# Carrying residual and choice weight in the routed rows of a mixture-of-experts kernel

### What does this kernel compute?

```python
x = x + tanh(g_xattn[0]) * xattn(layernorm(x), ctx, Wq, Wkv, Wout, bout)
# ffn, on xs = layernorm(x):
weights, sel = top_k(xs @ Wg, 2)
weights = softmax(weights, axis=1)
h = relu(einsum('td,edf->etf', xs, W1) + b1[:, None, :])
out_e = einsum('etf,efd->etd', h, W2) + b2[:, None, :]
out = einsum('tk,tkd->td', weights, out_e[sel, tok[:, None]])
x = x + tanh(g_ffn[0]) * out
```

### What was edited?

A routed row grows from 129 to 258 words: the normalised row, the residual (zeros in the second copy, written once at the start), the weight of the choice, and the row number. `x1` is kept in these rows only. ScalarE takes the exponential and VectorE the weight of each batch before its rows are scattered. Each result is read from PSUM with its bias and then, in a second operation, multiplied by its weight and added to the residual part of its row. At the end one addition a batch combines the two results. The buffer for them lies in that of the first expert weights.

```diff
-ROWW = D + 1
+ROWW = 2 * D + 2
+        def x1(b):
+            return rows[:, b % 2, 0, :, D:2 * D]
...
-                    pe.wait_ge(y_done, j - 1)
+                    pe.wait_ge(y_read, j - 1)
...
+            def odds(b):
+                act.wait_ge(gap_done, b + 1)
+                act.activation(bt(odd, b), bt(gap, b), ACT.Exp).then_inc(odd_done, 1)
...
                 if after:
                     take_recip(p)
+                if p >= 1:
+                    odds(p - 1)
...
-                if j == STEP["weights"]:
-                    act.wait_ge(counts_done, 1)
-                    act.activation(wts[:, 0, :], gap[:], ACT.Exp).then_inc(exp_w, 1)
+                if j == STEP["odds"]:
+                    odds(b)
...
-                    last = act.activation(second[:, n, :], yy[:, b, t, D:2 * D], ACT.Copy, scale=wts[:, 3, n:n + 1])
-                last.then_inc(second_done, 1)
...
+            def rate(b):
+                dve.wait_ge(odd_done, b + 1)
+                do(dve.tensor_scalar(part[:, 0, :], bt(odd, b), 1.0, None, ALU.add))
+                do(dve.reciprocal(part[:, 1, :], part[:, 0, :]))
+                do(dve.tensor_scalar(rows[:, b % 2, 0, :, 2 * D], part[:, 1, :], tg[:, 1:2], None, ALU.mult))
+                dve.tensor_tensor(rows[:, b % 2, 1, :, 2 * D], rows[:, b % 2, 0, :, 2 * D], bt(odd, b), ALU.mult).then_inc(rated, 1)
...
                 if after:
                     invert(p)
                     attend(p)
+                if p >= 1:
+                    rate(p - 1)
...
                 if after:
                     route(p)
+                    if b == B - 1:
+                        rate(p)
                     place(p)
...
-                dve.tensor_tensor(yt[:, r, :].unsqueeze(1), y_ps[j % 2].unsqueeze(1), b2_bc[:, ds(ex, 1), :], ALU.add).then_inc(y_done, 1)
+                dve.tensor_tensor(y_now[:, j % 2:j % 2 + 1, :], y_ps[j % 2].unsqueeze(1), b2_bc[:, ds(ex, 1), :], ALU.add).then_inc(y_read, 1)
+                dve.wait_ge(y_read, j + 1)
+                dve.scalar_tensor_tensor(yt[:, r, :], y_now[:, j % 2, :], xg[:, r, 2 * D:2 * D + 1], xg[:, r, D:2 * D], ALU.mult, ALU.add).then_inc(y_done, 1)
...
                 if j == STEP["place"]:
+                    rate(b)
                     place(b)
...
-                if j == STEP["weights"]:
-                    dve.wait_ge(exp_w, 1)
-                    do(dve.tensor_scalar(wts[:, 1, :], wts[:, 0, :], 1.0, None, ALU.add))
...
-                for t in range(T):
-                    n = T * b + t
-                    last = dve.scalar_tensor_tensor(acc[:, n, :], yy[:, b, t, 0:D], wts[:, 2, n:n + 1], x1[:, n, :], ALU.mult, ALU.add)
-                do(last)
-                dve.wait_ge(second_done, b + 1)
-                dve.tensor_tensor(res[:, T * b:T * b + T, :], acc[:, T * b:T * b + T, :], second[:, T * b:T * b + T, :], ALU.add).then_inc(res_done, 1)
+                dve.tensor_tensor(bt(res, b), yy[:, b, :, 0:D], yy[:, b, :, D:2 * D], ALU.add).then_inc(res_done, 1)
...
+                pool.wait_ge(rated, b + 1)
+                pool.wait_ge(set_p, 4)
```

More of the change, by code:

```diff
@@ L38 @@
 STEP = {"spread": 0, "project": 1, "residual": 3, "root": 4, "norm2": 4, "xs": 5, "logits": 6, "table2": 5, "used2": 6, "route": 8, "rank": 8, "place": 9,
-        "count": 9, "counts": 11, "table3": 12, "weights": 18, "send": 7}
+        "count": 9, "counts": 11, "table3": 12, "odds": 8, "send": 7}
 RA, RB = 0.703952253, 2.38924456
@@ L90, in constants @@
     ids = (2 * token + np.arange(2)[None, None, :, None]).reshape(P, -1)
-    pad = np.concatenate([np.zeros((P, D)), np.full((P, 1), NOWHERE)], 1)
+    pad = np.concatenate([np.zeros((P, ROWW - 1)), np.full((P, 1), NOWHERE)], 1)
     return c, np.concatenate([bits, ids, pad], 1).astype(np.int32)
@@ L133, in flamingo @@
         xb = sb("xb", [P, TILES, D])
-        x1 = sb("x1", [P, TILES, D])
         ctx_sb = sb("ctx_sb", [KEYS, B, D])
@@ L165, in flamingo @@
         gap = sb("gap", [P, TILES])
-        wts = sb("wts", [P, 4, TILES])
+        odd, part = sb("odd", [P, TILES]), sb("part", [P, 2, T])
         tb = sb("tb", [P, 4, E])
@@ L177, in flamingo @@
         yt = sb("yt", [P, R, D])
-        yy = sb("yy", [P, B, T, 2 * D])
-        acc, res, second = xb, x_sb, xn
+        y_now = sb("y_now", [P, 2, D])
+        yy = w1_sb[:].rearrange("p e f -> p (e f)")[:, 0:TILES * 2 * D].rearrange("p (b t k) -> p b t k", b=B, t=T)
+        res = x_sb
         ring = pb("ring", [P, BANKS, 512])
@@ L217, in flamingo @@
         dn_full, y_done = sem("dn_full"), sem("y_done")
-        exp_w, wts_done = sem("exp_w"), sem("wts_done")
+        gap_done, odd_done, rated, y_read = sem("gap_done"), sem("odd_done"), sem("rated"), sem("y_read")
         ld_y = [sem(f"ld_y{b}") for b in range(B)]
-        second_done, res_done, stored = sem("second_done"), sem("res_done"), sem("stored")
+        res_done, stored = sem("res_done"), sem("stored")
         block = st.enter_context(nc.Block())
@@ L707, in norm2 @@
                     n = T * b + t
-                    last = act.activation(rows[:, b % 2, 0, t, 0:D], x1[:, n, :], ACT.Identity, bias=sh2[:, n:n + 1], scale=rs2[:, n:n + 1])
+                    last = act.activation(rows[:, b % 2, 0, t, 0:D], x1(b)[:, t, :], ACT.Identity, bias=sh2[:, n:n + 1], scale=rs2[:, n:n + 1])
                 last.then_inc(xs_done, 1)
@@ L779, in _ @@
             b = B - 1
+            odds(b - 1)
             x_copy(0)
@@ L791, in _ @@
                     second_rows(b)
-                if j == STEP["weights"]:
-                    act.wait_ge(counts_done, 1)
-                    act.activation(wts[:, 0, :], gap[:], ACT.Exp).then_inc(exp_w, 1)
+                if j == STEP["odds"]:
+                    odds(b)
                 if j + 1 in FULL:
                     x_copy(j + 1)
-            act.wait_ge(wts_done, 1)
-            for b in range(B):
-                act.wait_ge(ld_y[b], 16)
-                for t in range(T):
-                    n = T * b + t
-                    last = act.activation(second[:, n, :], yy[:, b, t, D:2 * D], ACT.Copy, scale=wts[:, 3, n:n + 1])
-                last.then_inc(second_done, 1)
         @block.vector
@@ L907, in residual @@
                 dve.wait_ge(xb_done, b + 1)
-                dve.tensor_tensor(bt(x1, b).rearrange("p t d -> p (t d)"), bank("out", b), bt(xb, b).rearrange("p t d -> p (t d)"), ALU.add).then_inc(dve_read, 1)
+                if b >= 2:
+                    dve.wait_ge(*sent(b - 2))
+                dve.tensor_tensor(x1(b), bank("out", b).rearrange("p (t d) -> p t d", t=T), bt(xb, b), ALU.add).then_inc(dve_read, 1)
             def stats2(b):
                 dve.wait_ge(dve_read, READ["out", b][1])
-                stats(bt(x1, b), bt(stat2, b), bt(mv2, b), bt(v2, b))
+                stats(x1(b), bt(stat2, b), bt(mv2, b), bt(v2, b))
             def root2(b):
@@ L931, in route @@
                 do(dve.tensor_copy(topf[:], topi[:, :, 0:2].rearrange("p t k -> p k t")))
-                dve.tensor_tensor(bt(gap, b), top[:, :, 1], top[:, :, 0], ALU.subtract)
+                dve.tensor_tensor(bt(gap, b), top[:, :, 1], top[:, :, 0], ALU.subtract).then_inc(gap_done, 1)
                 do(dve.tensor_tensor(oh[:], C("expert").unsqueeze(1).to_broadcast([P, 2 * T, E]),
@@ L1079, in result @@
                     dve.wait_ge(y_out[r], 16 * w)
-                dve.tensor_tensor(yt[:, r, :].unsqueeze(1), y_ps[j % 2].unsqueeze(1), b2_bc[:, ds(ex, 1), :], ALU.add).then_inc(y_done, 1)
+                if j >= 2:
+                    dve.wait_ge(y_done, j - 1)
+                dve.tensor_tensor(y_now[:, j % 2:j % 2 + 1, :], y_ps[j % 2].unsqueeze(1), b2_bc[:, ds(ex, 1), :], ALU.add).then_inc(y_read, 1)
+                dve.wait_ge(y_read, j + 1)
+                dve.scalar_tensor_tensor(yt[:, r, :], y_now[:, j % 2, :], xg[:, r, 2 * D:2 * D + 1], xg[:, r, D:2 * D], ALU.mult, ALU.add).then_inc(y_done, 1)
             b = B - 1
@@ L1108, in _ @@
                     table(b)
-                if j == STEP["weights"]:
-                    dve.wait_ge(exp_w, 1)
-                    do(dve.tensor_scalar(wts[:, 1, :], wts[:, 0, :], 1.0, None, ALU.add))
-                    do(dve.reciprocal(wts[:, 1, :], wts[:, 1, :]))
-                    do(dve.tensor_scalar(wts[:, 2, :], wts[:, 1, :], tg[:, 1:2], None, ALU.mult))
-                    dve.tensor_tensor(wts[:, 3, :], wts[:, 0, :], wts[:, 2, :], ALU.mult).then_inc(wts_done, 1)
             for b in range(B):
                 dve.wait_ge(ld_y[b], 16)
-                for t in range(T):
-                    n = T * b + t
-                    last = dve.scalar_tensor_tensor(acc[:, n, :], yy[:, b, t, 0:D], wts[:, 2, n:n + 1], x1[:, n, :], ALU.mult, ALU.add)
-                do(last)
-                dve.wait_ge(second_done, b + 1)
-                dve.tensor_tensor(res[:, T * b:T * b + T, :], acc[:, T * b:T * b + T, :], second[:, T * b:T * b + T, :], ALU.add).then_inc(res_done, 1)
```

(7 more changed lines are left out.)

### What did one profiled run look like?

The page is one execution under the profiler, slowest core; times in us unless marked ns, Lnnn a source line. Parts: engine busy times, 40 slices in busy tenths (PEclk is TensorE's granted clock), DMA queues, the critical chain, the costliest instruction groups (busy, mean ns, idle before and its releaser), DMA issues.

```text
span 232.5 us, 5003 instructions
## 1 busy us (share of the span) xinstructions
PE 181.0 (78%) x1637; PEld 133.0 (57%) x1637; DVE 127.6 (55%) x469; ACT 103.5 (45%) x284; POOL 93.4 (40%) x128
## 2 busy tenths in 40 slices
PE   0479788997979995898686987998977999999000
PEld 0335234544446442564355977888967999998000
DVE  2456733822835366363777377868607556551065
ACT  0330344163061531507442576456654666665071
POOL 1029180084000472006703753377775555555200
PEclk9999889996788999599998899999999999999755
DMA  4799800000000010001113111223232222200194
GB/s 125 261 340 322 241 3 0 3 0 0 3 0 3 16 55 26 0 4 34 48 45 80 60 47 42 75 80 116 82 103 70 67 60 68 67 30 27 36 369 136
DMA packets 22840, 18.26 MB, mean 79 GB/s; under 512 B 2874, under 2 KB 20368, under 8 KB 22815
## 3 DMA queue, kind: packets, MB, share of 16 engines
q1 hardware_dynamic: 19391, 13.19, 19.3%
q0 software_dynamic: 2272, 4.22, 5.2%
q10 hardware_dynamic: 1152, 0.54, 0.9%
HBM read 12.08 MB, written 6.31 MB: 79 GB/s over the span
## 4 chain that ended last, share of the span: by engine, by line
PE 54%; DVE 18%; ACT 9%; issue 7%; DMA 6%; DVEq 1%; ACTq 1%; POOL 0%; POOLq 0%; SPq 0%
PE ring L604 12%; PE ring L616 12%; PE ring L429 6%; PE ring L406 4%; DMA bo<-in_L_xattn_bout_dram 4%; ACT pT L692 4%; PE o_ps L447 3%; PE ring L381 2%; PE ring L473 2%; PE s_ps L451 2%; PE ring L389 2%; DVE mx L875 2%; PE ring L594 2%; DMA yy<-expert_results 2%; ACT hT L775 2%
## 5 line engine op out<-in xcount | busy, mean ns | idle before, releaser
L775 ACT ACTIVATE hT<-ring,w_now 128x128 f32<-128x128 f32 x156 | 44.7, 371 | 26.7 <-PE ring L604 26.7
L1179 POOL DMA_INDIRECT rows_by_expert<-rows,slot x32 | 31.4, 983 | 59.1 <-issue 31.7
L1204 POOL DMA_INDIRECT expert_results<-yt,xg x39 | 39.2, 1005 | 31.7 <-DVE yt L1080 25.6
L604 PE MATMUL ring<-xgT,w_now 128*128 128x128 f32 x312 | 42.5, 280 | 5.3 <-issue 2.9
L616 PE MATMUL ring<-w_now,hT 128*128 128x128 f32 x312 | 41.8, 277 | 1.0 <-ACT hT L775 0.9
L604 PEld LDWEIGHTS ring<-xgT,w_now 128*128 128x128 f32 x312 | 38.7, 195 | 6.2 <-issue 3.3
L616 PEld LDWEIGHTS ring<-w_now,hT 128*128 128x128 f32 x312 | 37.9, 192 | 1.9 <-ACT hT L775 1.8
L692 ACT ACTIVATE pT<-ring 103x1024 f32<-103x1024 f32 (+1 forms) x24 | 23.7, 1020 | 30.1 <-PE ring L433 30.1
L875 DVE TENSOR_REDUCE mx<-ring 128x8 f32<-128x616 f32 x32 | 24.3, 795 | 18.2 <-PE ring L406 18.1
L406 PE MATMUL ring<-kblk,qT 32*128 32x308 f32 x128 | 23.9, 599 | 2.7 <-ACT pT L692 2.0
L429 PE MATMUL ring<-qT,kblk 32*103 32x512 f32 (+1 forms) x96 | 18.9, 685 | 4.6 <-DVE mx L875 3.6
(11 more groups left out here) (138 smaller groups left out, 206.9 us busy)
## 6 DMA issues: line engine op xcount, KB each, us to landing
xg<-rows_by_expert SPq DMA_DIRECT2D x39, 64.5 KB, 1.8
w_sb<-in_L_ffn_W_dram SPq DMA_DIRECT2D x1, 2048.0 KB, 10.1
w_sb<-in_L_ffn_W_dram SPq DMA_DIRECT2D x4, 512.0 KB, 9.5
yy<-expert_results SPq DMA_DIRECT2D x4, 512.0 KB, 5.0
x_sb<-in_x_dram SPq DMA_DIRECT2D x4, 256.0 KB, 10.8
out_dram<-x_sb SPq DMA_DIRECT2D x4, 256.0 KB, 2.3
cst<-in_constants_dram SPq DMA_DIRECT2D x1, 783.0 KB, 9.4
expert_results<-yt,xg POOLq DMA_INDIRECT x39, 2.3
```

The source lines that it names most:

```text
L604: mm = pe.matmul(up_ps[j % 2][:, k * P:k * P + P], w1_now[:, u, k * P:k * P + P], xgT[:, u, :], start=True, stop=True, skip_group_check=True)
L775: last = act.activation(hT[:, u, k * P:k * P + P], up_ps[j % 2][:, k * P:k * P + P], ACT.Relu, bias=w1_now[:, u, F + k:F + k + 1])
L1179: pool.indirect_dma_start(out=rows_dram, out_offset=bass.IndirectOffsetOnAxis(ap=slot[:, b % 2, k, t:t + 1], axis=0), in_=rows[:, b % 2, k ...
L1204: pool.indirect_dma_start(out=y_dram, out_offset=bass.IndirectOffsetOnAxis(ap=xg[:, r, D:ROWW].bitcast(i32), axis=0), in_=yt[:, r, :], in_ ...
```

### How fast was the old version?

| what | value |
|---|---|
| time, median of 3 | 236.92 us (236.47 to 237.38) |
| profiled execution, its own time | 234.39 us |
| its span in the trace | 232.5 us |
| granted TensorE clock, mean | 0.918 of full |
| busy PE / DVE / ACT / POOL | 181.0 / 127.6 / 103.5 / 93.4 us |
| result addition `yt` (L1080), each | 289 ns |
| load of `yy`, issue to landing | 5.0 us |

### What was expected?

VectorE was taken to bound the early tiles, TensorE the later ones. First tile +2.0, early tiles +2.8, last result +0.4, weights step -1.5, combine -2.4 gave +1.3, plus 0.2 for exponentials: 238.4 us, range 234.6 to 241.2.

### Faster or slower?

The edit cost 2.0% of the run time.

The changed kernel took 241.63 us (median of 4, 240.65 to 242.57) against 236.74 us for the kernel before beside it: 1.0202 times, 95% interval 1.0154 to 1.025, so 4.9 us slower. The profiled execution took 242.57 us, with a span of 240.7 us and a mean granted clock of 0.892; that of before had 232.5 us and 0.918.

What follows compares the result with a forecast made beforehand.

Steps and rivals of the forecast that it cites:

- TensorE's clock: The prediction has no term for the clock granted to TensorE; it only says TensorE sets the pace in the later tiles.
- The second VectorE operation on each result: Early tiles, until batch 3 is placed: five results each gain about 0.4 us, +2.0 us; the last tile's result +0.4 us.
- in the later tiles ... the extra work hides there: Later tiles: TensorE sets the pace and VectorE waits about 0.6 us a tile, so the second operation adds nothing.
- The weights of batch 3 ahead of its place: Early tiles, on VectorE before batch 3 is placed: computing its weights adds 0.8 us.
- The scatter of batch 1: Before the tiles: it waits for VectorE's weights, starts near 111.8 us instead of 105.94, and delays the first tile 2.0 us.
- The late weights step: The old weights step, behind which the chain shows 1.47 us of issue, goes away: -1.5 us.
- The combine: At the end: the old combine, 222.37 to 229.83 us, gives way to four additions of 0.69 us ending near 227.4: -2.4 us.
- The exponentials in attention: In attention: the exponentials add 0.2 us.

### Why was the prediction right in direction and wrong in size?

The forecast was 238.4 us, 1.5 us over the kernel before, from own costs of 5.4 us and savings of 3.9; measured were 4.9 us more. The main cause of the measured slowdown is twofold. The change puts work on the engines that TensorE waits for, by the stages of the traces 5.3 us of it against 4.0 us saved; and TensorE's clock was granted less, which had no place in the forecast. The mean granted clock was 0.898 over the four executions of the changed kernel and 0.915 over 41 of the kernel before, and by the spread of those 41 (1.5 us for 0.01 of clock) that is worth about 2.6 us, an estimate. Eleven matmuls whose results nothing reads, put into one of TensorE's waits in both kernels, brought the clock to 0.931 and 0.932 and the difference from 4.9 to 2.4 us by the medians; by the ratios it only went from 2.0% to 1.7%, so the clock's share of the whole is not shown as firmly as its cost in the stages. Point by point, from traces cut at the same places:

- **The second VectorE operation on each result** was forecast at 2.4 us: five results of 0.4 us up to batch 3's ranks and 0.4 us at the last. It cost 3.9 to 4.2 us and is the largest own cost. With the operation left out, the stretch from the first tile to batch 3's ranks was 2.5 to 2.7 us shorter and the next one, to tile 17, 1.1 us, and the last result came 0.4 us sooner; that kernel took 233.88 us against 235.03 for the kernel before. One step that failed was "in the later tiles ... the extra work hides there". That held from tile 17 on: 38.33 us to the last tile with the operation, 38.35 without it. It did not hold while batch 3's counts and table still shared VectorE with the results: there TensorE waited for the expert weights that VectorE copies into place (1.95 us in the changed trace, 0.86 before, 0.90 with the operation left out).
- **The weights of batch 3 ahead of its place** were forecast at 0.8 us and cost nothing: with nothing but the weights of each batch added to the kernel before, the stretch from batch 3's ranks to tile 17 took 20.40 us against 20.36.
- **The scatter of batch 1**, held until its weights are there, was forecast to make the first tile 2.0 us later, by its fetch. Where the clock stayed up, the weights and the hold made that stretch 1.0 to 1.4 us longer (21.30 and 21.71 us against 20.29 in the kernel before and 20.32 in it with TensorE's wait filled). With the wait filled and the weights of batches 0 and 1 computed early, so that nothing held the scatter, the stretch fell from 21.71 to 20.43. In the changed trace the fetch ended no wait at all: it went out 4.5 us ahead of the transpose.
- **TensorE's clock** had no term in the sum; this is the other step that failed, a cost put at nothing without a reason. Behind its wait of 3.05 us for the normalised rows, TensorE ran 10 us at a granted clock of 0.50, the lower of its two levels, 1.2 GHz; before, behind 2.69 us, the same stretch had 0.95. The stretch up to the first tile took 24.23 us against 21.71 with the wait filled, 2.5 us; the kernel without the second operation, which is the same program up to there with the same wait, took 21.92 in an execution whose clock came back sooner (0.84). Behind the wait of 1.95 us near tile 16 it fell again: from batch 3's ranks to tile 17 the changed kernel took 23.08 us, and 21.46 with the first wait filled, where the clock stayed up behind a wait of 1.96 us here: 1.6 us more. The kernel before with nothing added but the weights of each batch and the wait of the scatters for them took 1.022 times its time, and 1.004 with the first wait filled, but the kernel before with that wait filled took 0.982.
- **The late weights step** was forecast to give back 1.5 us and gave 2.0: from tile 17 to the last tile 38.35 us against 40.37. In three of the six traces that keep the step the clock fell behind its wait, and the stretch took 42.0 to 42.2 us; in those the change would save 3.6 to 3.9.
- **The combine** was forecast to give back 2.4 us and gave 2.0: from the last tile to the end 20.71 us against 22.70, without the second operation.
- **The exponentials in attention**, forecast at 0.2 us, were not measured by themselves.

Own costs and savings by these stages come to 4.1 + 1.2 - 2.0 - 2.0 = 1.3 us, close to the forecast 1.5. That agreement is luck: the operation was put 1.7 us too low, the hold and batch 3's weights together 1.6 too high. Even so the sum could only hold for a kernel whose clock doesn't move, and this kernel's clock moves. The Trainium skill, "TensorE: Matmul & The Clock Gate", section "What's actually happening", says of that clock that "the default state is throttled, and activity releases the throttle." The falls behind the waits agree with it, and so does the filling: 1.00 with the wait filled against 0.50. In the changed trace the release came late: TensorE was busy in all 10 us at 0.50 and got its clock back only behind them.

What stays open is the exact split. The filling also made the kernel before faster, 0.982 times, so that wait seems to cost it something too in some executions. With the wait filled in both, 2.4 us remain by the medians and 1.7% by the ratios, so between 0.8 and 2.5 us of the 4.9 went with the filling of that one wait. The length of the wait alone does not decide how far the clock falls: behind waits of 2.69 us the next 10 us had 0.95 in the kernel before and 0.83 in the changed kernel with the weights of batches 0 and 1 computed earlier, behind 3.05 and 3.06 us 0.50 and 0.84 in two traces of the same program, and 0.50 behind 2.90 us in the kernel before with the wait lengthened. The time of that last kernel, 236.76 us against 235.28, overlaps with that of the kernel before. What else decides was not found.

### What carries over to other kernels?

When a change lengthens a wait of TensorE, look at the granted clock behind the wait as well as at the wait, and in every execution: one wait of 3.05 us was followed by 10 us at half clock, and the same wait in another execution was not. To tell a late operand from a slow engine, see whether the late instruction waited for it or whether the engine was busy up to it; filling the wait with matmuls that nothing reads is a short test of the clock, and needs its control in the kernel before, which here got faster too. An operation that hides in the steady tiles has to be counted in every stretch where its engine has other work.

### What was not expected of the hardware?

The same program ran the same matmuls at different clocks in different executions: up to the first result the changed kernel and the one without the multiply-add are the same, and the 10 us behind the wait had 0.50 in one trace and 0.84 in the other. Small VectorE operations also stretched while GpSimd issued scatters late: the first guess of the root (4 elements a partition) took 0.45 us in the changed kernel against 0.17 with the weights of batches 0 and 1 computed earlier, and the cast of the tile counts 0.35 against 0.17. The guess (0.28 us longer) and a later step of the root (0.25 against 0.17) make up the growth of the wait from 2.69 to 3.05 us. In the changed trace the guess, that step and the cast each end within 0.01 us of the end of a scatter's issue on GpSimd (117.38, 118.65 and 119.93 us). In five traces the cast took 0.36 us, each time with its end within 0.01 us of the end of an issue; casts that ended 0.29 us or more before the end of an issue kept to 0.17, as did the guess and the cast in the kernel before, which met no end of an issue. So it is the last part of an issue that goes with the stretch; no run moved the issues alone to test it.
